# Query projection in three fp16 products instead of one fp32 product, with the first stage copies moved

**Trace summary.** How to read it: one execution, slowest core, us unless ns; L and a number is a source line. 1 busy time by engine, 2 the same in 40 slices (tenths; PEclk the granted TensorE clock), 3 DMA queues, 4 the chain that set the end, 5 groups by cost and what they waited for, 6 DMA issues and landing times.

```text
span 354.4 us, 6584 instructions
## 1 busy us (share of the span) xinstructions
PE 335.2 (95%) x2098; PEld 199.3 (56%) x2098; DVE 263.9 (74%) x462; ACT 193.4 (55%) x383; POOL 194.4 (55%) x161
## 2 busy tenths in 40 slices
PE   6989999999999999999999999989999998999995
PEld 6867543344334444454434454433345577999995
DVE  1466865796899799669799948979983678564864
ACT  2355564656747567545674745656767453445331
POOL 9215879484984985978598595745454500000000
PEclk9999999999999999999999999999999999999999
DMA  8999449924173353416407323450722500000100
GB/s 251 227 312 353 112 98 232 206 36 127 30 23 61 99 18 31 138 6 22 133 21 23 66 91 13 16 154 2 26 91 9 20 0 3 0 2 3 28 0 28
DMA packets 15083, 27.53 MB, mean 78 GB/s; under 512 B 4070, under 2 KB 10662, under 8 KB 14832
## 3 DMA queue, kind: packets, MB, share of 16 engines
q1 hardware_dynamic: 15056, 27.19, 40.7%
HBM read 17.99 MB, written 0.46 MB: 52 GB/s over the span
## 4 chain that ended last, share of the span: by engine, by line
PE 71%; DVE 16%; DMA 5%; issue 4%; ACT 1%; SPq 1%; DVEq 0%; ACTq 0%
PE bank L1100 19%; PE bank L1230 10%; PE bank L1075 8%; DVE mx_part L727 8%; PE bank L1201 8%; PE bank L1231 7%; PE bank L1215 5%; DMA W<-in_wq 5%; PE bank L1119 4%; DVE G L753 3%; PE bank L1041 2%; PE bank L1109 1%; PE bank L1063 1%; PE bank L1087 1%; PE bank L1013 1%
## 5 line engine op out<-in xcount | busy, mean ns | idle before, releaser
L420 POOL TENSOR_TENSOR G<-G 125x448 f32<-125x448 f32 x96 | 121.3, 1287 | 67.0 <-ACT G L617 67.0
L617 ACT ACTIVATE G<-bank 125x448 f32<-125x448 f32 x192 | 100.2, 544 | 79.4 <-PE bank L1231 77.0
L727 DVE TENSOR_REDUCE mx_part<-bank 128x1 f32<-128x500 f32 x168 | 105.6, 670 | 35.7 <-PE bank L1075 35.7
L1100 PE MATMUL bank<-G,V 125*64 125x448 f32 x384 | 82.8, 552 | 0.0
L1230 PE MATMUL bank<-Q_hi,K_both 128*125 128x448 f16 (+1 forms) x192 | 70.8, 369 | 1.6 <-ACT Q_lo L477 0.9
L1231 PE MATMUL bank<-Q_lo,K_hi 128*125 128x448 f16 (+1 forms) x192 | 67.7, 353 | 0.0
L1075 PE MATMUL bank<-K_both,Q_hi 128*128 128x500 f16 x168 | 59.7, 377 | 7.6 <-DVE mx_part L727 7.4
L753 DVE TENSOR_TENSOR G<-G 125x448 f32<-125x448 f32 x64 | 59.2, 945 | 4.7 <-ACT G L617 4.7
L1230 PEld LDWEIGHTS bank<-Q_hi,K_both 128*125 128x125 f16 x192 | 26.0, 136 | 39.0 <-issue 22.7
L1100 PEld LDWEIGHTS bank<-G,V 125*64 125x64 f32 x384 | 23.2, 136 | 35.3 <-issue 21.9
L1201 PE MATMUL bank<-kv,W 128*128 128x224 f16 x384 | 39.3, 259 | 0.0
(11 more groups left out here) (118 smaller groups left out, 347.9 us busy)
## 6 DMA issues: line engine op xcount, KB each, us to landing
G<-in_w_exp SPq DMA_DIRECT2D x8, 768.0 KB, 5.9
V<-roped SPq DMA_DIRECT2D x8, 336.0 KB
W<-in_wq SPq DMA_DIRECT2D x4, 512.0 KB, 16.3
W<-in_wo SPq DMA_DIRECT2D x1, 2048.0 KB, 10.0
kv<-in_ctx SPq DMA_DIRECT2D x1, 1680.0 KB
recip<-recip_row SPq DMA_DIRECT2D x14, 112.0 KB, 7.9
W<-in_kcq SPq DMA_DIRECT2D x1, 1536.0 KB, 13.0
K_hi<-K_both SPq DMA_DIRECT2D x8, 187.5 KB, 6.0
```

What stands on the lines that cost most here:

```text
L420: nc.gpsimd.tensor_tensor(to, a, Pr[:, (2 * t + j) % RING, :], ALU.add).then_inc(pool_added, 1)
L617: nc.scalar.activation(Pr[:, k % RING, :], ST[k % 3][0:KP, 0:HALF], ACT.Exp, scale=1.0 / QS)\
L727: nc.vector.tensor_reduce(mx_part[:, r, q:q + 1], MX[(c + i) % 2][:, 0:MXC], X_AXIS, ALU.max).then_inc(mx_read, 1)
L1100: last = nc.tensor.matmul(PV[64 * j:64 * j + 64, 0:HALF], V[c % 2][:, t, :], Pr[:, (2 * t + j) % RING, :], start=(t == 0), stop=(t == KT_N ...
```

**Starting point.**

| What | Before |
|---|---|
| time, median of three runs | 357.47 us |
| time of the profiled execution | 356.23 us |
| its span | 354.4 us |
| TensorE busy | 335.2 us (95%) |
| VectorE / ScalarE / GpSimd busy | 263.9 / 193.4 / 194.4 us |
| granted TensorE clock | 0.999 of full speed |
| first and last row of the queries' fp32 products of q_rest | 34.7 to 46.4 us |
| ScalarE copy of one 128x256 fold | 0.38 us |
| VectorE copy of one 128x256 fold | 0.42 us |
| VectorE maximum of one 128x500 chunk (L727), mean | 670 ns |
| ScalarE stage copies of q_two | 0.54 and 0.35 us |

**Computes.**

```python
xn = layernorm(x)                                  # x: 8 x 56 x 256
q_hk = (xn @ Wq.T).reshape(b, s, 16, 128)
q_big = einsum('bshk,hkq->bshq', q_hk, w_kc_q)
kv_rope = kv_c * cos + rotate_half(kv_c) * sin     # kv_c: 8 x 1500 x 64
q_r = einsum('bshq,hqr->bhsr', q_big, W_qr)
k_r = einsum('bld,hdr->bhlr', kv_rope, W_kr)
attn = softmax(einsum('bhsr,bhlr->bhsl', q_r, k_r), axis=-1)
ctx_c = einsum('bhsl,bld->bhsd', attn, kv_rope)
ctx_lat = einsum('bhsd,hkd->bshk', ctx_c, w_kc_kv)
x = x + ctx_lat.reshape(b, s, 2048) @ Wo.T
x = x + ffn(layernorm(x))                          # 7 routed experts, 3 picked, and a shared one
```

**Modification.** A3 is kept as a high and a low fp16 half, scaled by 64, instead of one fp32 matrix: ScalarE writes the high halves of all eight pairs, and VectorE makes each low half from the same PSUM bank once the high one is written. The normalised, transposed input is split in the same way: ScalarE writes the high half, and GpSimd the low half in two parts, one before and one after the low halves of the keys of batch 0. Each query product becomes three fp16 products (high by high, high by low, low by high) added up in PSUM. ScalarE makes stage_two of both halves after the high halves of both q_two, instead of behind each. Copies that scaled by 16 now scale by 16/64.

```diff
...
 UPS = 3
 QS = 16.0
+AS = 64.0
 WS, HS = 64.0, 16.0
 EW = 3 * 2 * HID
...
 def fold_on_act(s, p):
 
-    return s == 2 or p % 2 == 0
-
-
-def folds_until(s, p):
-
-    return sum(fold_on_act(*f) == fold_on_act(s, p) for f in FOLDS[:FOLDS.index((s, p)) + 1])
+    return s in (2, 4) or p % 2 == 0
+
+
+def fold_on_dve(s, p):
+
+    return s == 4 or not fold_on_act(s, p)
+
+
+def folds_until(on, s, p):
+
+    return sum(on(*f) for f in FOLDS[:FOLDS.index((s, p)) + 1])
 
 
...
         A2 = G[:, 6656:7680].rearrange("p (n c) -> p n c", n=PAIRS)
         A3T = G[:, 7680:9728].rearrange("p (n d) -> p n d", n=PAIRS)
-        A3 = G[:, 9728:11776].rearrange("p (n c k) -> p n c k", n=PAIRS, c=2)
+        A3_hi, A3_lo = (G[:, o:o + 1024].bitcast(F16).rearrange("p (n c k) -> p n c k", n=PAIRS, c=2) for o in (9728, 10752))
+        xq_lo, xq_hi = (G[:, o:o + TOK].bitcast(F16).rearrange("p (c n) -> p c n", c=2) for o in (2560, 3072))
         stage_two = G[:, 3584:4480].rearrange("p (n b s) -> p n b s", n=PAIRS, b=2)
         stage_q = G[:, 4480:7168].rearrange("p (n b s) -> p n b s", n=PAIRS, b=REST)
...
         consts_ready, clear_ready, wkr_spread = sem("consts_ready"), sem("clear_ready"), sem("wkr_spread")
         pool_seq, dve_seq = sem("pool_seq"), sem("dve_seq")
-        var_ready, std_ready, xn_ready, xt_made, xt_act = (
-            sem(n) for n in ("var_ready", "std_ready", "xn_ready", "xt_made", "xt_act"))
+        var_ready, std_ready, xn_ready, xt_made, xt_act, xq_hi_ready, xq_lo_ready = (
+            sem(n) for n in ("var_ready", "std_ready", "xn_ready", "xt_made", "xt_act", "xq_hi_ready", "xq_lo_ready"))
         fold_made, fold_act, fold_dve, two_made, q0_hi_ready, q0_hi_twin, two_staged, q0_lo_ready, q1_lo_staged, q0_lo_spread, q1_spread, q_made, q_staged, q_lo_staged, q_spread, vf_made, vf_ready = (
             sem(n) for n in ("fold_made", "fold_act", "fold_dve", "two_made", "q0_hi_ready", "q0_hi_twin", "two_staged", "q0_lo_ready", "q1_lo_staged",
...
                 nc.gpsimd.tensor_tensor(Sl[:, 2:, p], stage_q[:, p], Sh[:, 2:, p], ALU.subtract).then_inc(q_lo_staged, 1)
 
+            def x_low_part(lo, hi):
+                nc.gpsimd.tensor_tensor(xq_lo[:, :, lo:hi], xnT[:, :, lo:hi], xq_hi[:, :, lo:hi], ALU.subtract).then_inc(xq_lo_ready, 1)
+
+            pool.wait_ge(xq_hi_ready, 1)
+            x_low_part(0, 2 * SEQ)
+            pool.wait_ge(xq_lo_ready, 1)
             low(0, 0)
             pool.wait_ge(k_lo_ready, 1)
+            x_low_part(2 * SEQ, TOK)
+            pool.wait_ge(xq_lo_ready, 2)
             low_two(0)
             pool.wait_ge(in_cs, 64)
...
             fold_to = [lambda p: (A1[:, p], banks[p][0:96, 0:256]), lambda p: (A2T[:, p], banks[p][:, 0:128]),
                        lambda p: (A2[:, p], banks[p][:, 0:128]), lambda p: (A3T[:, p], banks[p][:, 0:256]),
-                       lambda p: (A3[:, p], banks[p][:, 0:256])]
+                       lambda p: (A3_hi[:, p], banks[p][:, 0:256])]
             def fold(s, p):
 
                 act.wait_ge(fold_made, FOLDS.index((s, p)) + 1)
                 to, of = fold_to[s](p)
                 if len(to.shape) == 3:
                     of = of.rearrange("p (c n) -> p c n", c=2)
-                copy(to, of).then_inc(fold_act, 1)
-
-            def spread_two(half):
+                copy(to, of, scale=AS if s == 4 else 1.0).then_inc(fold_act, 1)
+
+            def spread_hi(half):
 
                 act.wait_ge(two_made, half + 1)
                 part = HALVES[half]
                 part = slice(part[0], part[-1] + 1)
                 for j in range(2):
-                    copy(Qh[0:64, 0, j, part], two(half)[64 * j:64 * j + 64, :, 0], scale=QS).then_inc(q0_hi_ready, 1)
-                copy(stage_two[:, part], two(half), scale=QS)
-                copy(Sh[:, 1, part], two(half)[:, :, 1], scale=QS).then_inc(two_staged, 1)
+                    copy(Qh[0:64, 0, j, part], two(half)[64 * j:64 * j + 64, :, 0], scale=QS / AS).then_inc(q0_hi_ready, 1)
+
+            def spread_stage(half):
+
+                part = HALVES[half]
+                part = slice(part[0], part[-1] + 1)
+                copy(stage_two[:, part], two(half), scale=QS / AS)
+                copy(Sh[:, 1, part], two(half)[:, :, 1], scale=QS / AS).then_inc(two_staged, 1)
 
             act.wait_ge(in_wkr, 16)
...
                 copy(xnT[:, :, TP * i:TP * i + TP], banks[i][:, 0:2 * TP].rearrange("p (c n) -> p c n", c=2))\
                     .then_inc(xt_act, 1)
+            act.wait_ge(xt_act, TT)
+            copy(xq_hi, xnT[:]).then_inc(xq_hi_ready, 1)
             k_hi(0, 0)
             for half, part in enumerate(HALVES):
-                for s in (3, 4):
-                    for p in part[0::2]:
-                        fold(s, p)
+                for p in part[0::2]:
+                    fold(3, p)
+                for p in part:
+                    fold(4, p)
                 if half == 0:
                     kt(0, 0, 0)
-                spread_two(half)
+                spread_hi(half)
+            for half in range(2):
+                spread_stage(half)
             for p in range(PAIRS):
                 act.wait_ge(q_made, p + 1)
-                copy(stage_q[:, p], rest(p), scale=QS)
-                copy(Sh[:, 2:, p], rest(p), scale=QS).then_inc(q_staged, 1)
+                copy(stage_q[:, p], rest(p), scale=QS / AS)
+                copy(Sh[:, 2:, p], rest(p), scale=QS / AS).then_inc(q_staged, 1)
                 if p == 6:
                     k_hi(0, 1)
...
 
             fold_to = [lambda p: (A1[:, p], banks[p][0:96, 0:256]), lambda p: (A2T[:, p], banks[p][:, 0:128]),
-                       lambda p: (A2[:, p], banks[p][:, 0:128]), lambda p: (A3T[:, p], banks[p][:, 0:256]),
-                       lambda p: (A3[:, p], banks[p][:, 0:256])]
+                       None, lambda p: (A3T[:, p], banks[p][:, 0:256])]
             def fold(s, p):
 
...
                     of = of.rearrange("p (c n) -> p c n", c=2)
                 nc.vector.tensor_copy(to, of).then_inc(fold_dve, 1)
+
+            def fold_low(p):
+
+                dve.wait_ge(fold_act, folds_until(fold_on_act, 4, p))
+                nc.vector.scalar_tensor_tensor(A3_lo[:, p], banks[p][:, 0:256].rearrange("p (c n) -> p c n", c=2), AS, A3_hi[:, p],
+                                               ALU.mult, ALU.subtract).then_inc(fold_dve, 1)
 
             dve.wait_ge(in_wkr, 16)
...
 
             x_flat = x_sb[:, :, :].rearrange("p i d -> p (i d)")
-            for s in (3, 4):
-                for p in HALVES[0][1::2]:
-                    fold(s, p)
+            for p in HALVES[0][1::2]:
+                fold(3, p)
+            for p in HALVES[0]:
+                fold_low(p)
             dve.wait_ge(kt_made, 2)
             nc.vector.tensor_copy(K_both[0][:, 6:12, :],
                                   AUX[1][:, :].bitcast(F16).rearrange("p (t k) -> p t k", k=128)[:, 0:6, 0:KP]).then_inc(kt_ready, 1)
             spread_two(0)
-            for i, s in ((0, 3), (2, 4)):
-                for p in HALVES[1][1::2]:
-                    fold(s, p)
+            for p in HALVES[1][1::2]:
+                fold(3, p)
+            for i in range(2):
                 first_row(i)
-                first_row(i + 1)
+            for i, p in ((2, 4), (3, 6)):
+                fold_low(p)
+                fold_low(p + 1)
+                first_row(i)
             spread_two(1)
             for i in range(4, CHUNKS):
...
             def folded(s, p):
 
-                pe.wait_ge(fold_act if fold_on_act(s, p) else fold_dve, folds_until(s, p))
+                if fold_on_dve(s, p):
+                    pe.wait_ge(fold_dve, folds_until(fold_on_dve, s, p))
+                else:
+                    pe.wait_ge(fold_act, folds_until(fold_on_act, s, p))
 
             pe.wait_ge(consts_ready, 1)
...
                     last.then_inc(fold_made, 1)
 
+            terms = [(A, X, c) for c in range(2) for A, X in ((A3_hi, xq_hi), (A3_hi, xq_lo), (A3_lo, xq_hi))]
+
             def q_two(half):
 
+                pe.wait_ge(xq_lo_ready, 1)
                 folded(4, 2 + half)
                 for p in HALVES[half]:
                     folded(4, p)
-                    for c in range(2):
-                        at = 2 * SEQ * (p % 4)
-                        last = nc.tensor.matmul(TWO_BANKS[half][:, at:at + 2 * SEQ], A3[:, p, c, :], xnT[:, c, 0:2 * SEQ],
-                                                start=(c == 0), stop=(c == 1))
+                    at = 2 * SEQ * (p % 4)
+                    for i, (A, X, c) in enumerate(terms):
+                        last = nc.tensor.matmul(TWO_BANKS[half][:, at:at + 2 * SEQ], A[:, p, c, :], X[:, c, 0:2 * SEQ],
+                                                start=(i == 0), stop=(i == len(terms) - 1))
                 last.then_inc(two_made, 1)
 
             def q_rest(p):
 
+                if p == 0:
+                    pe.wait_ge(xq_lo_ready, 2)
```

(6 more changed lines are left out.)

**After the run.** Change in run time: +0.34%.

The changed kernel took 357.85 us (median of 20 runs, 356.74 to 359.7), the kernel before 356.46 us in 20 runs of its own. The ratio is 1.0034, with a 95% interval of 1.0017 to 1.0050: about 1.2 us slower. Ten of the changed kernel's 20 runs, and seven of 33 other runs of the kernel before, had a lower mean granted clock (0.989 to 0.995 of full speed) and took 1.8 and 1.4 us longer by the median; with those left out the medians are 357.19 us and 356.43 us, 0.76 us apart, which is near the 0.9 us between the two profiled spans.

A forecast was written before the change was run, and what follows sets the result against it. GpSimd, started late by the moved stage copies, was to bound the start of batch 0: key transposes 1.1 to 1.2 us later, all else unchanged, so about +1.1 us, giving 358.5 us (357.0 to 359.6 in 8 of 10 cases).

The forecast's parts named there:

- The number: Whole kernel: predicted 358.5 us, between 357.0 and 359.6 in 8 of 10 cases.
- the sum: Start of batch 0: transposes 1.1 to 1.2 us later, all else unchanged, so about +1.1 us.
- Slower by over 0.3%: Whole kernel: outcome given chance 0.48, against 0.37 for within 0.3% and 0.15 for faster by over 0.3%.
- GpSimd's chain: Before batch 0: low_two(0) to key low halves, 12.7 + 1.6 us from 36.6, ending at 50.9 to 51.1.
- The second q_two: Query products of the second half: serial high folds and low folds delay its end about 0.5 us, 34.5 to 35.0.
- The loop of products and maxima: Before batch 0: cheaper q_rest save 2.3 us at most, 1.2 to 1.5 us since VectorE's maxima pace it.
- The maxima: VectorE's row maxima before batch 0: would end about 1 us earlier than before.
- GpSimd's later work: GpSimd's later sums: slip about 2.5 us, which its idle time in batch 0 should take.
- The other side: Before batch 0: GpSimd's chain shorter, kernel 1 to 1.5 us faster, about 356.2 us; faster by over 0.3% had 0.15.

**Why the prediction was right.**

The prediction was 358.5 us, 1.1 us above the kernel before, by this reasoning: TensorE and VectorE finish the row maxima earlier, but GpSimd, started late, delivers the low key halves of batch 1 later than they were needed before. That mechanism is what the runs show.

The main cause, measured: the change moved the stage copies (ScalarE's copies of full query values out of PSUM, from which GpSimd subtracts the high halves) behind the second q_two, the query products of the second four pairs. So GpSimd's fixed list of work began at 36.30 us instead of 30.47, and the low key halves of batch 1 were done at 50.7 us. TensorE idled 1.79 us for them, and the key transposes that precede batch 0 began at 50.76 us instead of 49.89. What follows the transposes took 304.5 us in both kernels. Bringing those low halves forward by one swap in GpSimd's list, with nothing else changed, gave 355.19 us against 357.85, and a span 1.6 us shorter. Moving the stage copies alone, with the old fp32 products, gave 357.25 us and delayed the transposes by 0.75 us, counted from the end of the second q_two; the whole change delays them by 0.77 us counted in that way (0.87 us on the plain time axis). The fp16 products alone, with the stage copies where they were, gave 355.45 us, 0.26% below the kernel before.

Point by point:

- **The number.** 358.5 is the 1.1 us of the sum on top of 357.47, the median of the first three runs of the kernel before. Over 20 runs that median is 356.46, so the start of the sum was 1.0 us too high; that the number still landed 0.65 us from 357.85 is in part luck, for the measured difference was larger than 1.1, at 1.4 us by the medians and 1.2 by the ratio. The two profiled executions show 0.9. "Slower by over 0.3%" had the largest chance; at 0.34%, with an interval from 0.17 to 0.50%, the runs don't settle on which side of that line it is.
- **GpSimd's chain.** From the low halves of the first queries to the low key halves it was said to take 12.7 + 1.6 us from 36.6 and to end at 50.9 to 51.1. It began at 36.30 and ended at 50.71: 14.4 us. The sum held because that chain has no wait left inside it, so old durations add up. It began 0.3 us earlier than counted, since the second q_two ended 0.4 us earlier and the copies behind it took 1.7 us, not 1.6. TensorE idled 1.79 us for it, where over 2 had been said.
- **The second q_two.** It was said to end 0.5 us later because of the serial folds, at 35.0 us. It ended at 34.57, 0.1 us later than before. The term was too large: the last low fold was indeed done 1.1 us later than the last fold before (34.03 us against 32.90), but the products got cheaper. Those of the first half took 1.34 us for 24 in fp16 instead of 1.83 for 16 in fp32, and of the second half's 24 only the last twelve had to wait for its last two low folds. Four high folds on ScalarE took 1.21 us in a row, 0.3 each, where a fp32 fold had taken 0.38.
- **The loop of products and maxima.** The alternation of query products (one q_rest per pair) with row maxima was to save 1.2 to 1.5 us in all. One turn went from 1.55 to 1.40 us (two turns are 44.17 - 41.37), so six turns saved about 0.9. A q_rest did shrink from 1.13 to 0.85 us, but then the pair of maxima (1.3 us) and the handshake between two PSUM banks set the pace.
- **The maxima.** They were to end about 1 us earlier, and ended at 47.29 instead of 48.93, 1.6 us earlier; 0.6 of it was from VectorE's two copies of the high halves ending sooner. A short VectorE write behind them then took 0.82 us instead of 0.19 (see the last section), so that their result was ready 1.0 us earlier, at 48.35 instead of 49.35. All of this was hidden behind GpSimd.
- **GpSimd's later work.** Its sums of batch 0 began at 59.35 us instead of 57.18, and batch 0 took it without loss, as said.
- **The other side.** The strongest way to a faster kernel was that GpSimd's chain is shorter than added up, with 356.2 us. It was not, but the same gain appeared as soon as GpSimd's list was reordered: 355.19 us with the key low halves put ahead of the low halves of the later batches' queries, and 355.45 us with the rotary part moved to the front.

The Trainium skill, FP8 and Floating Point Precision, section TensorE Precision Notes, says that a true fp32 product is four passes through the array. By that rule three fp16 products cost three quarters. The traces agree: 1.13 us for one fp32 q_rest, and 0.85 us for its six fp16 products in the run with the fp16 products and the old place of the stage copies.

**What to carry to other kernels.**

An engine off the critical path works through a fixed list; before delaying its first input, add up its list from there to the first thing that another engine waits for, and compare it with the idle time just before that point (here 3.65 us idle, a 5.8 us later start, and 1.4 us between the result and its use). Once such a list sets the end, cheaper work elsewhere buys nothing: the same fp16 products were worth 0.9 us with the old copy order and none with the new one (357.85 us with them, 357.25 without). Look then at the order of the list before the size of the work: the one swap that put the awaited result first shortened the profiled span by 1.6 us.

**What the runs showed of the hardware.**

Two kinds of short VectorE operation ended only when the GpSimd operation running beside them ended; a third kind was not held. The fp16 write of 7 maxima per partition (mx16) took 0.19 us in the kernel before and 0.82 us with the change. In the changed kernel, 47.4 to 48.6 us:

```profile
46.73 2.38 POOL L446 TENSOR_TENSOR W<-G,W 128x336 f16<-128x336 f32 x3
...
47.53 0.82 DVE L766 TENSOR_SCALAR mx<-mx 128x7 f16<-128x7 f32 x1
```

The three GpSimd subtractions take 0.79 us each (3.16 for four), so one starts at 47.53 and ends near 48.32, and VectorE ends at 48.35. With the fp16 products and the stage copies where they were, the subtractions start at 48.88 and the next one at 49.67; VectorE began at 49.27 and took 0.46, to 49.73. With the key low halves put ahead in GpSimd's list one started at 47.75, and VectorE took 0.85, from 47.74 to 48.59. In the kernel before, one ran from 48.50 to 49.29, and VectorE's 0.19 us ended at 49.35:

```profile
48.50 3.16 POOL L439 TENSOR_TENSOR W<-G,W 128x336 f16<-128x336 f32 x4
...
48.95 0.17 DVE L734 TENSOR_REDUCE mx<-mx_part 128x7 f32<-128x21 f32 x1
49.16 0.19 DVE L736 TENSOR_SCALAR mx<-mx 128x7 f16<-128x7 f32 x1
```

The row between them is the one that was not held: the reduction of 21 partial maxima to 7, also from SBUF to SBUF, took 0.17 us in the middle of that same subtraction, and 0.17 us in every other run. So a small VectorE operation beside GpSimd is not slow as such; which operation it is decides.

In the kernel before it was one of the Q_hi copies that paid:

```profile
35.13 0.98 POOL L398 TENSOR_TENSOR rot<-kv,cs 125x384 f32<-125x384 f32 x1
35.25 0.94 DVE L811 COPY Q_hi<-Q_hi 64x224 f16<-64x224 f16 x1
```

Its three sisters took 0.21, 0.21 and 0.37 us, and in the changed kernel, where GpSimd was idle then, all four took 0.21. With the fp16 products and the stage copies where they were, one of the four took 0.77 us, from 36.67 to 37.44, beside a GpSimd operation from 36.31 to 37.37. That VectorE waited for GpSimd is read from these ends alone, which lie within 0.1 us of each other each time. The maxima, which read PSUM, kept 0.67 us whatever GpSimd did. The Trainium skill, GPSIMD Engine Reference, section Key points, says that GpSimd shares its SBUF interfaces with VectorE and that they contend when VectorE uses a two-port mode or two SBUF inputs. The trace agrees in direction; which mode these operations ran in, no run here shows.
